# Context attention: denominators inverted as 112x16 between two transfers, row maxima written into the query stack by transfers

### What is the reference?

```python
def _L0_xattn_ref(q, k, v, W_q, W_k, W_v, W_o, b_o):
    ...
    qh = jnp.einsum('bsd,hdk->bhsk', q, W_q)
    kh = jnp.einsum('bsd,hdk->bhsk', k, W_k)
    vh = jnp.einsum('bsd,hdk->bhsk', v, W_v)
    scores = jnp.einsum('bhqk,bhsk->bhqs', qh, kh) * inv_sqrt_dk
    attn = jax.nn.softmax(scores, axis=-1)
    ctx = jnp.einsum('bhqs,bhsk->bhqk', attn, vh)
    ctx = ctx.transpose(0, 2, 1, 3).reshape(b, s, h * d_k)
    return ctx @ W_o.T + b_o
...
x = _layernorm(x + _L0_xattn_ref(x, ctx_1024, ctx_1024, ...), axis=-1)
```

### What was edited?

The row maxima no longer pass through a matmul and two ScalarE copies (unit `shift`). SyncE writes them, 112x8 of 2 bytes, to a DRAM tensor with the two axes exchanged, and two further transfers put them into rows 0 and 64 of the query stack; the rows of the key stack hold -1 in place of 1. The denominators are no longer spread by a matmul, copied by ScalarE and inverted in four reciprocals of 128x112. SyncE gathers the four rows of sums into 112x16, one reciprocal inverts them, a second transfer puts them back into the sums, and the matmul then spreads the inverted values, which VectorE multiplies from PSUM. The unit den stands at chunk 9 instead of 5.

```diff
-    PLAN = {0: [("K", 0)], 2: [("K", 1)], 4: [("K", 2), ("shift", 0)], 5: [("den", 0)],
-            6: [("V", 0)], 8: [("V", 1)], 10: [("V", 2)], 11: [("y", 0)]}
+    PLAN = {0: [("K", 0)], 2: [("K", 1)], 4: [("K", 2)], 6: [("V", 0)],
+            8: [("V", 1)], 9: [("den", 0)], 10: [("V", 2)], 11: [("y", 0)]}
...
+        top_turned = nc.dram_tensor("c0_top_turned", (2, 8, PT), F16, kind="Internal").ap()
         sums = sb("c0_sums", [128, HG, 2, S])
-        den = sb("c0_den", [128, HG, 2, S])
+        heads = sb("c0_heads", [128, HG, 2, S])
+        den = sb("c0_den", [PT, 16])
...
+        def den_rows():
+            return sums[24:128:R, :, :, :].rearrange("p a b c -> p (a b c)").rearrange("p (r w) -> p r w", w=16)
...  SyncE, step s
+                if has(s, -1, B - 1):
+                    sp.wait_ge(top_made, s + 2)
+                    sp.dma_start(top_turned[h].rearrange("c p -> p c"), top[:],
+                                 allow_slow_non_contiguous=True).then_inc(top_saved, 16)
                 if has(s, -3, B - 4):
                     sp.wait_ge(ctx_split, 3 * (s + 4))
                     sp.dma_start(ctx_f32[:], dram["ctxT"][s + 4]).then_inc(ctx_loaded, 16)
...
                     sp.dma_start(Qst[v][0:128:64, :, :, :], zeros[0:2]).then_inc(stacked[1 - h], 16)
-                    if not first:
-                        stack_keys()
+                if h == 0 and units.has("den", s):
+                    sp.wait_ge(o_moved, s)
+                    sp.dma_start(den[:], den_rows()).then_inc(den_gathered, 16)
+                    sp.wait_ge(rden_made, i)
+                    sp.dma_start(den_rows(), den[:]).then_inc(rden_spread, 16)
+                if has(s, -1, B - 1):
+                    sp.wait_ge(top_saved, 16 * (s + 2))
+                    wait_pos(sp, e_ready, CHUNKS * s)
+                    for half in range(2):
+                        sp.dma_start(Qst[(u + 1) % SLOTS][64 * half:64 * half + 1, :, 2 * half:2 * half + 2, :],
+                                     top_turned[h, half:8:2, :]).then_inc(shift_made[h], 16)
+                if units.has("K", s) and not first:
+                    stack_keys()
...  TensorE
-            def shift(s, u, i, k):
...
             def denominators(s, u, i, k):
-                pe.wait_ge(o_moved, s)
+                pe.wait_ge(rden_spread, 16 * i)
...
             def scores(s, u, i, c):
                 if c == 0:
-                    units.wait_read(pe, s - 1, i, ("shift", 0))
+                    pe.wait_ge(shift_made[1 - h], 32 * (s // 2 + 1))
...  VectorE
-                    if h == 0 and units.has("den", s) and 5 <= c < 5 + HG:
-                        nc.vector.reciprocal(den[:, j, :, :], den[:, j, :, :]).then_inc(rden_made, 1)
-                            nc.vector.tensor_tensor(den[:], sums[:], den[:], ALU.mult).then_inc(heads_made, 1)
+                    if h == 0 and units.has("den", s) and c == 6:
+                        dve.wait_ge(den_gathered, 16 * i)
+                        nc.vector.reciprocal(den[:], den[:]).then_inc(rden_made, 1)
+                    if h == 0 and units.has("den", s) and c == 9:
+                        units.wait_ready(dve, s, i, ("den", 0))
+                        nc.vector.tensor_tensor(heads[:]..., sums[:]..., psE[..., 0:BLK], ALU.mult)
...  ScalarE
-            def move_shift(s, u, i, k):
-            def move_denominators(s, u, i, k):
```

More of the change, by code:

```diff
@@ L541 @@
     SLOTS = 2
-    PER_STEP = {"exp": CHUNKS, "V": 3, "K": 3, "shift": 1, "den": 1, "y": 1}
-    PLAN = {0: [("K", 0)], 2: [("K", 1)], 4: [("K", 2), ("shift", 0)], 5: [("den", 0)],
-            6: [("V", 0)], 8: [("V", 1)], 10: [("V", 2)], 11: [("y", 0)]}
+    PER_STEP = {"exp": CHUNKS, "V": 3, "K": 3, "den": 1, "y": 1}
+    PLAN = {0: [("K", 0)], 2: [("K", 1)], 4: [("K", 2)], 6: [("V", 0)],
+            8: [("V", 1)], 9: [("den", 0)], 10: [("V", 2)], 11: [("y", 0)]}
     AFTER = [[[unit for unit in plan.get(c, []) if h == 0 or unit[0] not in ("den", "y")] for c in range(CHUNKS)]
@@ L555, in has @@
     def has(kind, s):
-        low, high = {"exp": (0, B), "V": (-1, B - 1), "K": (-3, B - 3), "max": (-2, B - 2), "shift": (-1, B - 1),
+        low, high = {"exp": (0, B), "V": (-1, B - 1), "K": (-3, B - 3), "max": (-2, B - 2),
                      "den": (2, B + 1), "y": (2, B + 1)}[kind]
@@ L564, in count @@
     def count(self, kind, k, s, i):
-        turn = {"exp": s, "V": s + 1, "K": s + 3, "shift": s + 1, "den": i - 1, "y": i - 1}[kind]
+        turn = {"exp": s, "V": s + 1, "K": s + 3, "den": i - 1, "y": i - 1}[kind]
         return self.PER_STEP[kind] * turn + k + 1
@@ L631, in context_attention @@
         top = sb("c0_top", [PT, 8], F16)
-        ident_f16 = sb("c0_ident_f16", [128, 128], F16)
+        top_turned = nc.dram_tensor("c0_top_turned", (2, 8, PT), F16, kind="Internal").ap()
         sums = sb("c0_sums", [128, HG, 2, S])
-        den = sb("c0_den", [128, HG, 2, S])
+        heads = sb("c0_heads", [128, HG, 2, S])
+        den = sb("c0_den", [PT, 16])
         psE = ps("c0_psE", [128, 2, 2, 512])
@@ L646, in context_attention @@
         stacked = [sem(f"c0_stacked{v}") for v in range(2)]
[L647 to L651, removed]
+        den_gathered, rden_made, rden_spread = (sem(f"c0_{n}") for n in ("den_gathered", "rden_made", "rden_spread"))
+        k_hi_made, k_split, top_made, top_saved = (sem(f"c0_{n}") for n in (
+            "k_hi_made", "k_split", "top_made", "top_saved"))
+        shift_made = [sem(f"c0_shift_made{v}") for v in range(2)]
+        max_ready, max_read, av_done, o_moved = (sem(f"c0_{n}") for n in ("max_ready", "max_read", "av_done", "o_moved"))
         ready = {k: sem(f"c0_{k}_ready") for k in Units.PER_STEP}
@@ L712, in _ @@
         def _(pool):
-            fills = ((ones, 1.0), (zeros[:], 0.0), (own_head[:], 0.0),
+            fills = ((ones, -1.0), (zeros[:], 0.0), (own_head[:], 0.0),
                      *((own_head[R * j:R * j + R, j:j + 1], 1.0) for j in range(HG)), (V3[:, :, :, :, 24:R], 0.0),
@@ L835, in output @@
                 units.wait_free(pe, s, h, i, ("y", 0))
-                pe.wait_ge(heads_made, i)
+                units.wait_read(pe, s, i, ("den", 0))
                 bank = psE[:, units.slot(h, ("y", 0)), 0, :]
                 for j in range(HG):
-                    mm = nc.tensor.matmul(bank[0:PT, 0:128], den[:, j, :, :], wo[:, j, :],
+                    mm = nc.tensor.matmul(bank[0:PT, 0:128], heads[:, j, :, :], wo[:, j, :],
                                           start=(j == 0), stop=(j == HG - 1))
@@ L868, in weighted_values @@
                 mm.then_inc(av_done, 1)
-            make = {"V": values, "K": keys, "shift": shift, "den": denominators, "y": output}
+            make = {"V": values, "K": keys, "den": denominators, "y": output}
             def step(s, u, i):
@@ L920, in move_sums @@
                     if h == 1:
-                        wait_pos(dve, heads_made, i)
+                        wait_pos(dve, read["den"], i)
                     nc.vector.tensor_copy(sums[:, :, 1 - h, :], psO[:, :, 0:S]).then_inc(o_moved, 1)
@@ L941, in step @@
                             nc.vector.bn_stats(core.stats[:, i - 2, :], x[:, i - 2, :])
-                    if h == 0 and units.has("den", s) and 5 <= c < 5 + HG:
[L943 to L946, removed]
-                        nc.vector.reciprocal(den[:, j, :, :], den[:, j, :, :]).then_inc(rden_made, 1)
[L948 to L951, removed]
-                            nc.vector.tensor_tensor(den[:], sums[:], den[:], ALU.mult).then_inc(heads_made, 1)
+                    if h == 0 and units.has("den", s) and c == 6:
[3 more added lines that the diff above has]
+                        units.wait_ready(dve, s, i, ("den", 0))
+                        wait_pos(dve, ready["y"], i - 1)
+                        nc.vector.tensor_tensor(heads[:].rearrange("p a b c -> p (a b c)"),
+                                                sums[:].rearrange("p a b c -> p (a b c)"),
+                                                psE[:, units.slot(h, ("den", 0)), 0, 0:BLK],
+                                                ALU.mult).then_inc(read["den"], 1)
                 if units.has("max", s):
                     dve.wait_ge(max_read, 2 * CHUNKS * (s + 3))
-                    wait_pos(dve, ready["shift"], s + 2)
+                    wait_pos(dve, top_saved, 16 * (s + 2))
                     nc.vector.tensor_reduce(top[:], thirds[:], AX.X, ALU.max).then_inc(top_made, 1)
@@ L965, in _ @@
             core.wait_small(act, "c0")
-            nc.scalar.copy(ident_f16[:], core.ident[:]).then_inc(ident_made, 1)
             nc.scalar.activation(wk_hi[:].rearrange("k (r g) -> k r g", g=GROUPS), by_row(wk), ACT.Copy,
@@ L1001, in move_keys @@
                                      ACT.Copy, scale=1.0 / W_SCALE).then_inc(read["K"], 1)
-            def move_shift(s, u, i, k):
[L1004 to L1011, removed]
-            def move_denominators(s, u, i, k):
```

(1 more changed line is left out.)

### What does the profiler show before the change?

How to read it: one execution, slowest core, us unless ns; L and a number is a source line. 1 busy time by engine, 2 the same in 40 slices (tenths; PEclk the granted TensorE clock), 3 DMA queues, 4 the chain that set the end, 5 groups by cost and what they waited for, 6 DMA issues and landing times. The chain is left out here.

```text
span 1513.3 us, 44749 instructions
## 1 busy us (share of the span) xinstructions
PE 1250.0 (83%) x17559; PEld 878.7 (58%) x17559; DVE 1022.8 (68%) x2390; ACT 813.5 (54%) x1334; POOL 511.0 (34%) x544
## 2 busy tenths in 40 slices
PE   5983799999999999999998669997996877662795
PEld 2761256666666666666665447775773654442695
DVE  3771878888888888888886256665774443336796
ACT  1552267777777777777776542223552764442122
POOL 3314766665566665566650030001311000003000
PEclk9895579999999999999999859998997998975798
DMA  4003333323233232333320020004701799903300
GB/s 116 2 0 88 116 113 113 108 94 103 94 113 113 89 110 85 113 113 113 107 74 2 2 84 1 1 0 135 199 0 63 215 251 251 253 21 134 87 2 25
DMA packets 57880, 140.12 MB, mean 93 GB/s; under 512 B 21104, under 2 KB 30688, under 8 KB 56832
## 3 DMA queue, kind: packets, MB, share of 16 engines
q1 hardware_dynamic: 57728, 137.88, 30.7%
HBM read 92.65 MB, written 0.95 MB: 62 GB/s over the span
## 5 line engine op out<-in xcount | busy, mean ns | idle before, releaser
L933 DVE TENSOR_REDUCE c_thirds<-c_ring 112x1 f32<-112x500 f32 x768 | 480.9, 669 | 93.7 <-PE c_ring L807 91.1
L1027 ACT ACTIVATE c_P<-c_psE 125x896 f32<-125x896 f32 x384 | 351.1, 919 | 122.2 <-PE c_psE L850 120.1
L807 PE MATMUL c_ring<-c_Kst,c_Qst 64*112 64x500 f16 x768 | 173.1, 396 | 17.9 <-DVE c_thirds L933 12.5
L850 PE MATMUL c_psE<-c_Qst,c_Kst 64*125 64x112 f16 x3072 | 169.0, 230 | 17.6 <-ACT c_P L1027 9.8
L754 POOL TENSOR_TENSOR c_k_hi<-c_keys_f,c_one 128x500 f16<-128x500 f32 x96 | 97.9, 1020 | 220.7 <-ACT c_keys_f L1000 182.0
L862 PE MATMUL c_psO<-c_P,c_V 125*32 125x168 f32 x3072 | 170.2, 315 | 0.0
L850 PEld LDWEIGHTS c_psE<-c_Qst,c_Kst 64*125 64x125 f16 x3072 | 118.9, 134 | 75.7 <-ACT c_P L1027 46.8
L725 POOL TENSOR_TENSOR c_ctx_lo<-c_ctx_f,c_ctx_hi 128x500 f16<-128x500 f32 x96 | 108.9, 1135 | 7.5
L757 POOL TENSOR_TENSOR c_k_lo<-c_keys_f,c_k_hi 128x500 f16<-128x500 f32 x96 | 108.8, 1133 | 7.5
L865 PE MATMUL c_psO<-c_P,c_V 125*32 125x56 f32 x3072 | 108.9, 214 | 0.0
L865 PEld LDWEIGHTS c_psO<-c_P,c_V 125*32 125x32 f32 x3072 | 100.5, 111 | 10.6
(11 more groups left out here) (317 smaller groups left out, 2550.8 us busy)
## 6 DMA issues: line engine op xcount, KB each, us to landing
c_ctx_f<-in_ctxT SPq DMA_DIRECT2D x32, 750.0 KB
c_Kst<-c_k_hi SPq DMA_DIRECT2D x64, 375.0 KB
c_ctxT<-in_ctxT SPq DMA_DIRECT2D x32, 750.0 KB, 24.5
c_rows<-in_ctx SPq DMA_DIRECT2D x32, 672.0 KB
c_Kst<-c_k_lo SPq DMA_DIRECT2D x32, 375.0 KB
c_Qst<-c_q_hi SPq DMA_DIRECT2D x64, 56.0 KB
m_spread<-m_flat SPq DMA_DIRECT2D x8, 392.0 KB, 7.9
c_mask<-in_mask SPq DMA_DIRECT2D x32, 82.0 KB
```

The source lines that it names most:

```text
L807: nc.tensor.matmul(ring[k % Units.RING][0:PT, 0:THIRD], Qst[v][strips[half], g, 2 * half:2 * half + 2, :], Kst[v][strips[half], g, THIRD * ...
L850: mm = nc.tensor.matmul(psE[0:CHUNK, units.slot(h, unit), half, PT * g:PT * (g + 1)], Kst[u][rows, g, CHUNK * c:CHUNK * (c + 1)], Qst[u][r ...
L933: nc.vector.tensor_reduce(thirds[:, tile, third:third + 1], ring[k % Units.RING][0:PT, 0:THIRD], AX.X, ALU.max).then_inc(max_read, 1)
L1027: nc.scalar.activation(P[:, c % P_SLOTS, :, :].rearrange("p g (a n) -> p a g n", a=2), psE[0:CHUNK, units.slot(u % 2, ("exp", c)), :, 0:2 ...
```

### How long did it take before?

| what | value |
|---|---|
| time, median of 3 runs | 1509.39 us (1506.67 to 1512.12) |
| the profiled execution's own time | 1515.08 us |
| its span in the profile | 1513.3 us |
| TensorE busy | 1250.0 us (83% of the span) |
| VectorE busy | 1022.8 us (68%) |
| ScalarE busy | 813.5 us (54%) |
| GpSimd busy | 511.0 us (34%) |
| packets of the transfers from SyncE's queue | 57728, 137.88 MB, 30.7% of 16 engines' span |

### What was predicted before the run?

TensorE was taken to set the pace in the steady steps. Saving 2.7 us per pair, 43 us over about 16 pairs, less 8 us for late key stacks, left 35 us: 1475 us, range 1456 to 1520.

### Did it help?

Slower: a run takes 19.7% more time than it did.

The changed kernel took 1808.57 us (median of 4 runs, 1801.99 to 1815.8), the kernel before 1510.76 us in runs beside it: a ratio of 1.1973, 95% interval 1.1915 to 1.2031. It is slower by 298 us.

A forecast was written before the change was run, and what follows sets the result against it.

The forecast's parts named there:

- TensorE sets the pace, and there is no clock to be won: Steady steps: TensorE busy 18.87 of 19.30 us (odd) and 20.22 of 22.10 (even), granted clock 1.00 in both.
- The shift matmuls are worth 0.7 us a step: an odd step of 18.6 us: Every step: removing them saves TensorE 0.55 + 0.15 = 0.7 us, making an odd step some 18.6 us.
- Most of the even step's idle time goes: 20.1 us: Even step: of 1.9 us TensorE idle about 0.5 us stays, making the step some 20.1 us.
- The transfers on SyncE's queue cost 0.5 us per pair, because the key stacks come late: Even step: two transfers delay the key stacks, the next step's maxima wait; 0.5 us per pair, 8 us in all.
- the price of the 2-byte pieces: Head of each step, before the context load: 896 pieces of 2 bytes on SyncE's queue, price shown by no row.
- key stacks issued 13 us into the even step: Even step: issue moves from 9.7 us to an estimated 13 us, after gather, reciprocal at chunk 6 and return.
- The way to the other side: the store takes 10 us, the gather waits behind it, and an even step grows by 5 us, 1560 us: Slow 2-byte writes stall VectorE at chunk 6, key stacks come late; even step 5 us longer net; chance of slower 0.21.

### Why was the prediction wrong?

I forecast 1475 us; the changed kernel took 1808.57 us. The main cause is one transfer: the store that turns the row maxima into DRAM in 896 pieces of 2 bytes, all within 1,792 bytes. In the step looked at it takes 16.4 us from issue to landing, and while such a store is under way TensorE, and with it VectorE and ScalarE, stand still, in the steps looked at for 6.4 us (VectorE, even step) and 8.4 us (odd step) at a stretch, so that every step grew by about 9 us (odd step 19.30 to 28.44 us, even step 22.10 to 31.01). A pair grew by 59.45 - 41.40 = 18.05 us, 289 us over 16 pairs, of the 298 us measured. This store alone, added to the kernel before and read by nobody, brought 1510.28 to 1837.7 us; with its pieces 512 bytes apart the kernel took 1513.66 us; and the whole change with the same bytes stored unturned, in pieces of 16, took 1467.11 us. Against that last kernel a pair is 59.45 - 37.93 = 21.5 us longer: 16.1 us of it are idle time of TensorE, 5.4 us its longer busy time, at the lower clock.

- *TensorE sets the pace, and there is no clock to be won.* Right: with the store in pieces of 16 bytes TensorE is busy 18.28 of 18.62 us in the odd step, at a granted clock of 1.00. What I didn't see is that there was clock to be lost: in the changed kernel it fell to 0.89 and 0.88 after the pauses.
- *The shift matmuls are worth 0.7 us a step: an odd step of 18.6 us.* Right: 18.62 us with the store in pieces of 16 bytes.
- *Most of the even step's idle time goes: 20.1 us.* Right in kind and somewhat too careful: 19.31 us with the store in pieces of 16 bytes, and 20.06 us with the denominators' part alone, which still has the shift. That part alone took 1478.56 us, a ratio of 0.9831.
- *The transfers on SyncE's queue cost 0.5 us per pair, because the key stacks come late.* This is the step that failed. I wrote that no row shows the price of the 2-byte pieces, and then let them stand at nothing in the sum. They cost 21.5 us per pair, the difference between storing in pieces of 2 and of 16 bytes. With the cheap pieces the rest of the sum came within 8 us of its 1475 us (1467.11). The part that I did price, key stacks issued 13 us into the even step, came as said (12.6 us in the kernel with pieces of 16 bytes) and cost nothing: the next step's maxima didn't wait.
- *The way to the other side: the store takes 10 us, the gather waits behind it, and an even step grows by 5 us, 1560 us.* The right suspect, with the wrong mechanism and so too small a size. I made it a matter of who waits for the store's landing, and so of even steps alone. But the store alone, with nobody waiting for its data, cost 327 us, and in the changed kernel odd steps grew as much as even ones. The sum was off too: 16 even steps of 5 us, less 0.7 us for each odd step, make about 1580 us and not 1560. And I gave it the smaller chance, though nothing in the rows spoke against it.

The Trainium skill, on the page "DMA: Bandwidth & Descriptors", in "Rules for kernel authors", says that a last dimension that isn't contiguous becomes one descriptor per element, and to rearrange so that it is. The trace agrees: the profile of the changed kernel counts 91287 packets, and that with pieces of 16 bytes 66199, and 91287 - 66199 = 25088 is 32 times 896 - 112. The same page, under "Specifications", says that below 512 bytes the engine reads, modifies and writes. By itself that doesn't give the price here: pieces of 2 bytes that lay 512 bytes apart landed in 2.9 us and cost nothing that can be told, dense ones took some 16 us.

Why TensorE pauses is open. The instructions at which it pauses don't wait for the store, and the release of the other engines comes over 8 us after the matmuls that they wait for were recorded. Whether its instruction loading, its semaphore updates or something else hangs on the same memory was not tried, nor how close two pieces have to lie. The packets of the instruction loading took no longer in the changed kernel, 1073 ns on average from 300 to 800 us against 1113 before. The recording itself suffered: of the store's 512 landing signals (32 stores, 16 each) the trace of the changed kernel holds 259, that with pieces of 16 bytes all 512. Whether the engines pause as long when nothing is recorded isn't shown.

### What carries over to other kernels?

When a change adds a transfer of a kind that no row of the profile prices, its price is the largest unknown of the sum: it gets a wide range, not a zero. Don't turn an axis by storing single elements into DRAM next to each other: stored as they lie, the same bytes gave 1467.11 us in place of 1808.57, though that kernel leaves out the turn, and what turning elsewhere costs isn't shown. Elements set 512 bytes apart keep the turn and cost nothing that one run can tell (1513.66 against 1510.28 us), though nothing read them there. And a transfer's cost isn't only its landing: look in each step for pauses that its data can't explain.

### What did the runs show of the hardware that was not expected?

- 896 pieces of 2 bytes into 1,792 bytes of DRAM took 16.4 us to land, 896 pieces that start 512 bytes apart 2.9 us, and 112 pieces of 16 bytes, dense again, 1.4 us. The store's own packets look cheap in all three, 8 ns each on average; the price shows in the loads behind them and in the pauses.
- A store to DRAM that nobody reads stopped compute engines for 6 to 8 us at a time in the two steps looked at. The issue of what is queued behind such a store can be held up too: in the even step shown of the changed kernel, one transfer of the query stack took SyncE 5.63 us to issue, its neighbour 0.55.

```profile
506.25 0.55 SPq L713 DMA_DIRECT2D c_Qst<-c_q_lo  x1
506.84 5.63 SPq L713 DMA_DIRECT2D c_Qst<-c_q_hi  x1
```
